# The chunked delta rule of a four-layer sequence kernel: scaling after the output projection, block placing on GpSimd, one product for the level masks

**Profiler page.** How to read it: one execution, slowest core, us unless ns; L and a number is a source line. 1 busy time by engine, 2 the same in 40 slices (tenths; PEclk the granted TensorE clock), 3 DMA queues, 4 the chain that set the end, 5 groups by cost and what they waited for, 6 DMA issues and landing times. The chain is left out here.

```text
span 8043.8 us, 271416 instructions
## 1 busy us (share of the span) xinstructions
PE 6799.7 (85%) x118712; PEld 4816.6 (60%) x118712; DVE 5751.5 (72%) x10171; ACT 3577.8 (44%) x6436; POOL 2800.7 (35%) x1921
## 2 busy tenths in 40 slices
PE   7999789999998898898998998998997798445566
PEld 3444478888886566666665665665664555345434
DVE  6666379999997786786885885885886577842366
ACT  3555245555554565564664664664664222210121
POOL 0110023332332673673773773773772000011000
PEclk8999599999999999999999999999998899555557
DMA  0000000000000321221221221221220000000000
GB/s 15 1 1 1 2 6 5 4 4 4 4 3 10 78 73 48 69 75 44 73 74 43 73 75 42 76 75 42 76 76 17 16 1 2 2 3 4 5 0 14
DMA packets 187953, 249.14 MB, mean 31 GB/s; under 512 B 58998, under 2 KB 85493, under 8 KB 185845
## 3 DMA queue, kind: packets, MB, share of 16 engines
q1 hardware_dynamic: 186740, 231.40, 11.0%
HBM read 27.84 MB, written 2.10 MB: 4 GB/s over the span
## 5 line engine op out<-in xcount | busy, mean ns | idle before, releaser
L1702 POOL TENSOR_TENSOR XNT<-XNT 128x1024 f32<-128x1024 f32 x384 | 907.0, 2362 | 317.9 <-DVE XNT L1871 312.8
L1773 PE MATMUL wa_front<-w_wqkv,wa_xT 128*128 128x512 f32 x1920 | 941.4, 614 | 30.0 <-ACT wa_qT L1766 11.1
L1705 POOL TENSOR_TENSOR XNT<-XNT,wa_rnorm 128x1024 f32<-128x1024 f32 x320 | 608.7, 1902 | 256.6 <-ACT wa_rnorm L1728 232.2
L1773 PEld LDWEIGHTS wa_front<-w_wqkv,wa_xT 128*128 128x128 f32 x1920 | 334.7, 194 | 296.6 <-issue 256.7
L1868 DVE TENSOR_TENSOR XNT<-wa_front,w_scaled 128x1024 f32<-128x1024 f32 x320 | 390.3, 1220 | 159.4 <-PE wa_front L1773 159.4
L447 PE MATMUL a0h_ring<-a0h_QT,a0h_KT 32*128 32x512 f32 (+3 forms) x1536 | 443.8, 549 | 14.4 <-ACT a0h_E L565 10.4
L565 ACT ACTIVATE a0h_E<-a0h_ring 128x512 f32<-128x512 f32 (+1 forms) x640 | 320.5, 555 | 279.9 <-PE a0h_ring L447 278.6
L1871 DVE TENSOR_TENSOR XNT<-wa_front,w_scaled 128x512 f32<-128x512 f32 x640 | 409.2, 681 | 0.0
L1878 DVE TENSOR_REDUCE wa_least<-wa_sq 128x16 f32<-128x1024 f32 x320 | 380.0, 1187 | 14.6 <-ACT wa_sq L1720 12.6
L1720 ACT ACTIVATE wa_sq<-wa_front 128x1024 f32<-128x1024 f32 x320 | 326.0, 1020 | 133.4 <-PE wa_front L1773 105.2
L1779 PEld LDWEIGHTS wa_front<-consts,XNT 128*128 128x128 f32 x2560 | 277.9, 142 | 158.4 <-POOL XNT L1705 109.5
(11 more groups left out here) (621 smaller groups left out, 17523.9 us busy)
## 6 DMA issues: line engine op xcount, KB each, us to landing
wa_v_look<-wa_v_all SPq DMA_DIRECT2D x960, 128.0 KB, 2.4
wa_v_look<-wa_v_all SPq DMA_DIRECT2D x640, 64.0 KB, 2.1
wal_v_look<-wal_v_all SPq DMA_DIRECT2D x192, 128.0 KB, 2.4
wal_v_look<-wal_v_all SPq DMA_DIRECT2D x128, 64.0 KB, 2.1
w_wqkv<-in_L_ffn_Wqkv_dram SPq DMA_DIRECT2D x6, 1024.0 KB, 6.4
w_wo<-in_L_ffn_Wo_dram SPq DMA_DIRECT2D x6, 512.0 KB, 6.9
w_wqkv<-in_L_ffn_Wqkv_dram SPq DMA_DIRECT2D x12, 256.0 KB, 7.7
f2w_raw<-in_L_ffn_w_dram SPq DMA_DIRECT2D x48, 64.0 KB, 1.9
```

The source lines that it names most:

```text
L1702: g.tensor_tensor(rot[:, at], rot[:, at], part[:, at], ALU.add).then_inc(s[summed], 1)
L1705: g.tensor_tensor(rot[:, at], rot[:, at], spread(rnorm[:, at, :], HDW), ALU.mult).then_inc(s[done], 1)
L1773: last = pe.matmul(front[:, first + i, :], x_of(which), wqkv[:, (2 * n + i) * 512:(2 * n + i + 1) * 512], start=True, stop=True)
```

**Timings so far.**

| | before |
|---|---|
| median of 3 runs | 8070.39 us (8049.4 to 8073.55) |
| profiled execution, its time | 8045.66 us |
| its span in the trace | 8043.8 us |
| PE busy | 6799.7 us, 85% |
| DVE busy | 5751.5 us, 72% |
| ACT busy | 3577.8 us, 44% |
| POOL busy | 2800.7 us, 35% |

**Computes.**

```python
beta = jax.nn.sigmoid(bb)
g = -jnp.exp(A_log) * jax.nn.softplus(aa + dt_bias)
alpha = jnp.exp(g)

def step(S, inp):
    q_t, k_t, v_t, beta_t, alpha_t = inp
    S = S * alpha_t[..., None, None]
    kv = jnp.einsum('bhk,bhkv->bhv', k_t, S)
    S = S + jnp.einsum('bhk,bhv->bhkv', k_t, (v_t - kv) * beta_t[..., None])
    o_t = jnp.einsum('bhk,bhkv->bhv', q_t, S)
    return (S, o_t)
...
S, o = lax.scan(step, S0, (qt, kt, vt, bt, at))
o = o.transpose(1, 0, 2, 3)
var = jnp.mean(jnp.square(o), axis=-1, keepdims=True)
o = o * lax.rsqrt(var + EPS) * norm_w
o = o * (z * jax.nn.sigmoid(z))
out = jnp.einsum('btv,hv->bth', o.reshape(b_, t_, VAL_DIM), out_w)
```

**Modification.** Three things change in the chunk loop. VectorE no longer multiplies y by the reciprocal root mean square of each token; the unscaled y is transposed and projected, and the factor, a number per token and batch, is applied when the projection is added to X, in four operations, one for each batch. The diagonal blocks of XT are no longer copied by VectorE in four pieces of 32 partitions; GpSimd writes the whole 128x512 tile as the product of XTc, broadcast along the row of blocks, with a block-diagonal mask. And the five level masks are applied by GpSimd in one product of 128x640 instead of one of 128x128 and one of 128x512; the product sb now comes ahead of it in GpSimd's order.

```diff
--- before.py
+++ after.py
@@ -959,10 +959,10 @@
     o, osq, y, yT, newS = (st.sb(n, four) for n in ("o", "osq", "y", "yT", "newS"))
     bank = [st.ps(f"bank{n}", (P, G, P)) for n in range(8)]
     s = st.sems("xs_ready raw_ps raw_copied conv_ready hist_kept ga_ready dt_ps E_ready sb_ready "
-                "strict_ready incl_ready gram_ps N_ready Nc_ready lev0_ready lev_ready zt_ps zt_ready t_ps T_ready "
+                "strict_ready incl_ready gram_ps N_ready Nc_ready lev_ready zt_ps zt_ready t_ps T_ready "
                 "T64a_ready T64b_ready x_ps X_ready x4_ready x5_ready x6_ready ktok_ps ktok_ready vtok_ps vtok_ready z_ps tanh_ready "
                 "gatez_ready qk_ps AT_ready kS_ps qS_ps qS_used R_ready u_ps u_ready uend_ready o_ps o_done s_ps "
-                "loaded scaled w_ps w_ready newS_ready s_used msq_ready std_ready y_ready yT_ps yT_ready out_ps added chain")
+                "loaded scaled w_ps w_ready newS_ready s_used msq_ready std_ready rstd_ready y_ready yT_ps yT_ready out_ps added chain")
     K, T0 = 0, TAPS - 1
     QC = 1
     LZ, LX, LD = 6, 6, 5
@@ -1321,20 +1321,24 @@
                     if r >= 1:
                         g.wait_ge(s["s_used"], r)
                     g.tensor_tensor(newS[:], S[:], spread(of_chunk(decays[:, 2], r), P), ALU.mult).then_inc(s["newS_ready"], 1)
+                if j is not None:
+                    if j >= 1:
+                        g.wait_ge(s["strict_ready"], j)
+                    g.tensor_tensor(sb[:], c.strict.unsqueeze(1).broadcast_to(four),
+                                    spread(of_chunk(nb_all[:], j), P), ALU.mult).then_inc(s["sb_ready"], 1)
                 if q is not None:
                     g.wait_ge(s["Nc_ready"], q + 1)
                     if q >= 1:
                         g.wait_ge(s["zt_ps"], LZ * q)
                         g.wait_ge(s["X_ready"], LD * q)
-                    g.tensor_tensor(lev[:, 0], Nc[:], small[:, 0:1, :].broadcast_to(tiny), ALU.mult).then_inc(s["lev0_ready"], 1)
-                    g.tensor_tensor(lev[:, 1:SMALL], Nc[:].unsqueeze(1).broadcast_to([P, SMALL - 1, G, 32]),
-                                    small[:, 1:SMALL, :].unsqueeze(2).broadcast_to([P, SMALL - 1, G, 32]),
+                    g.tensor_tensor(lev[:], Nc[:].unsqueeze(1).broadcast_to([P, SMALL, G, 32]),
+                                    small[:, 0:SMALL, :].unsqueeze(2).broadcast_to([P, SMALL, G, 32]),
                                     ALU.mult).then_inc(s["lev_ready"], 1)
-                if j is not None:
-                    if j >= 1:
-                        g.wait_ge(s["strict_ready"], j)
-                    g.tensor_tensor(sb[:], c.strict.unsqueeze(1).broadcast_to(four),
-                                    spread(of_chunk(nb_all[:], j), P), ALU.mult).then_inc(s["sb_ready"], 1)
+                    g.wait_ge(s["X_ready"], LD * (q + 1))
+                    g.tensor_tensor(XT[:, q % 2].rearrange("p b (k x) -> p b k x", x=32),
+                                    XTc[:].unsqueeze(2).broadcast_to([P, G, 4, 32]),
+                                    c.head_blocks.rearrange("p (k x) -> p k x", x=32).unsqueeze(1).broadcast_to([P, G, 4, 32]),
+                                    ALU.mult).then_inc(s["x4_ready"], 1)
                 if j is not None:
                     g.wait_ge(s["E_ready"], j + 1)
                     g.wait_ge(s["sb_ready"], j + 1)
@@ -1386,11 +1390,6 @@
                     v.tensor_tensor(XTc[:], bank[4][:, :, 0:32], XTc[:], ALU.add).then_inc(s["X_ready"], 1)
                     v.wait_ge(s["X_ready"], LD * q + n + 1)
                     v.transpose(flat(T[:]), flat(XTc[:])).then_inc(s["T_ready"], 1)
-
-                def place():
-                    for k in range(4):
-                        last = v.tensor_copy(XT[quarter(k), slot, :, quarter(k)], XTc[quarter(k)])
-                    last.then_inc(s["x4_ready"], 1)
 
                 if q is not None:
                     v.wait_ge(s["gram_ps"], q + 1)
@@ -1408,7 +1407,9 @@
                                     spread(of_chunk(g_all[:], j), P),
                                     ALU.mult).then_inc(s["ga_ready"], 1)
                 if q is not None:
-                    v.wait_ge(s["lev0_ready"], q + 1)
+                    v.wait_ge(s["lev_ready"], q + 1)
+                    if q >= 1:
+                        v.wait_ge(s["x4_ready"], q)
                     v.tensor_tensor(XTc[:], lev[:, 0], ident, ALU.add).then_inc(s["X_ready"], 1)
                     v.wait_ge(s["X_ready"], LD * q + 1)
                     if q >= 1:
@@ -1417,8 +1418,12 @@
                     v.transpose(flat(T[:]), flat(XTc[:])).then_inc(s["T_ready"], 1)
                 if e is not None:
                     v.wait_ge(s["out_ps"], e + 1)
+                    v.wait_ge(s["rstd_ready"], e + 1)
                     mine = X[:].rearrange("p (b t) d -> p b t d", b=G)[:, :, e % BLOCKS, :]
-                    v.tensor_tensor(mine, bank[4][:], mine, ALU.add).then_inc(s["added"], 1)
+                    for b in range(G):
+                        last = v.scalar_tensor_tensor(out=mine[:, b], in0=bank[4][:, b, :], scalar=rstd[:, b:b + 1],
+                                                      in1=mine[:, b], op0=ALU.mult, op1=ALU.add)
+                    last.then_inc(s["added"], 1)
                 if r is not None:
                     v.wait_ge(s["u_ps"], r + 1)
                     v.tensor_tensor(u[:], bank[7][:], beta, ALU.mult).then_inc(s["u_ready"], 1)
@@ -1445,12 +1450,10 @@
                 convolve(0, 1, T0)
                 if r is not None:
                     v.wait_ge(s["o_done"], r + 1)
-                    v.tensor_tensor(y[:], o[:], gatez[:, r % 2], ALU.mult)
+                    v.tensor_tensor(y[:], o[:], gatez[:, r % 2], ALU.mult).then_inc(s["y_ready"], 1)
                 grow(3)
                 convolve(1, 0, 2)
                 grow(4)
-                if q is not None:
-                    place()
                 convolve(1, 2, T0)
                 if q is not None:
                     v.wait_ge(s["x_ps"], LX * q + 5)
@@ -1468,8 +1471,7 @@
                     v.tensor_copy(XT[0:64, slot, :, 64:P], bank[4][0:64, :, 0:64]).then_inc(s["x6_ready"], 1)
                 if r is not None:
                     v.wait_ge(s["std_ready"], r + 1)
-                    chain(v.reciprocal(rstd[:], std[:]))
-                    v.tensor_tensor(y[:], y[:], spread(rstd[:], P), ALU.mult).then_inc(s["y_ready"], 1)
+                    v.reciprocal(rstd[:], std[:]).then_inc(s["rstd_ready"], 1)
             v.wait_ge(s["added"], CHUNKS)
     st.end_step()
```

**Outcome.** The kernel needs nearly the same time, 0.36% less.

| | before | after |
|---|---|---|
| median of 10 runs | 8071.24 us (8042.36 to 8077.21) | 8039.64 us (8016.15 to 8046.12) |
| ratio | | 0.9964, 95% interval 0.9954 to 0.9974 |
| profiled execution, its span | 8043.8 us | 8041.3 us |
| DVE busy | 5751.5 us | 5639.3 us |
| POOL busy | 2800.7 us | 2879.1 us |

The account below looks back on a forecast made before the run. TensorE was taken to bound the chunk loop, so only its waits could be won: 30 us on y and the placed blocks, less 10 us given back, leaves about 20 us, 8070 to 8050 us; range 8028 to 8078 us.

Parts of the forecast that it names:

- TensorE sets the pace: Chunk loop: TensorE busy 22.94 of 23.92 us a step; only its 0.98 us standing still can be won.
- The scaling takes 1494 ns because GpSimd works beside it: Scaling of y on VectorE: 1494 ns against about 690 ns for products of its size, lengthened by GpSimd.
- VectorE does some 3 us less per step: VectorE in the chunk loop: copies (1.9 us a step) and scaling go, output addition grows to 1.1 us.
- Together the two waits are 30 us: TensorE's waits that end: 12.6 us on the scaled y, 17.5 us on the placed blocks.
- A third, 10 us, is given back: Later level masks, and four additions ahead of u, uend and o, delay XTc's next growing: 10 us lost.
- The blocks will be ready: Diagonal blocks placed by idle GpSimd: its product takes about 1.3 us, in time for TensorE.
- Slower if the mask product or the addition delays T by 0.8 us a step: First or following transposed T held up in 64 steps: 51 us against 30 won, 8091 us; slower has chance 0.10.
- The sum: Whole kernel: about 20 us won, 8070 - 20 = 8050 us, a gain of 0.25%.

**Why the kernel became faster, and where the forecast was right and wrong.**

**The main cause** is where the scaling of y by the reciprocal root mean square stood in VectorE's queue, and how long it took there. It ran beside GpSimd's product newS and took 1539 ns instead of 691. TensorE waited for its result, and behind it in VectorE's order came N, the masked matrix with which the next triangular inverse begins. With the scaling moved to the output addition as the only change, the loop fell from 1491.8 to 1474.5 us. With the scaling left in place and only newS held back until it was done, so that it took 691 ns, the loop fell to 1459.1 us. With the whole change and the old product computed again at its place into an unread tile, the loop rose from 1461.8 to 1504.3 us. The second cause is the placing of the diagonal blocks by GpSimd: alone it brought 14.4 us. The masks as one product brought nothing (1.6 us more alone; within 0.5 us beside the other parts).

**Step by step.**

- *TensorE sets the pace, only the 0.98 us of a step in which it is shown idle can be won, and VectorE's saving counts only where TensorE waits.* That VectorE's load is not what counts was right, and the step won less than the 0.98 us. VectorE's load fell by 1.73 us a step and the step by 0.52 us; with placing alone, 118.9 us of copies bought 14.4 us, about the 17.5 us that TensorE had waited for them. The idle time was not a strict bound, though: of the 30.0 us, 11.8 us came out of time in which the profile shows TensorE busy. And as a way of finding the places it was too narrow: it looked at waits on the operation's own result. The unread product shows that an operation nobody waits for can cost 42.5 us, through what stands behind it: N, then ScalarE's copies, then TensorE's wait on the copy of y's transposes, yT (14.9 us before it was put in, 49.3 us with it), and on T, the transposed block that each level of the inverse multiplies by (37.5 and 50.3 us).
- *The scaling takes 1494 ns because GpSimd works beside it.* Right: with newS held back it took 691 ns. The forecast did not ask what holding newS back would bring by itself: it shortened the loop by 32.7 us, at least as much as the whole change.
- *VectorE does some 3 us less per step.* Too much: 1.73 us in the step, 1.7 us on average. The copies and the scaling went as forecast and XTc's first addition lost 1.07 us more, but ga, beside the masks, grew by 1.34 us, and the last operation of the convolution, beside the placing, from about 0.75 to 1.63 us. As the load does not set the pace, this did not show in the time.
- *Together the two waits are 30 us: 12.6 on y and 17.5 on the blocks.* This term was too small. The blocks were sized well (14.4 us alone). The wait on y was read from the matmuls' idle time, 0.18 us in the step looked at, while TensorE got past the transposes 0.40 us sooner once y was ready; the weight load ahead of it had stood still for 17.6 us in all rather than 12.6. Over 63 steps 0.40 us is an estimated 25 us. Another 0.10 us a step, which the forecast did not have, came from the earlier first T. With one addition in place of the four, so that nothing is given back for their length, the loop was 49.4 us shorter than before: that is the gross gain, where the forecast had 30.
- *A third, 10 us, is given back, by the long mask product or the longer addition.* The step is right and its size about half of what was measured: against one addition of the old length, the four cost 19.4 us. (Against the kernel before, the second T comes 0.19 us later a step, an estimated 12 us; there it was somewhat late already.) Of the two causes named only the addition was one. The masks could be put back as two products without effect (1461.3 against 1461.8 us), while one addition in place of four, without the scaling, brought the loop to 1442.4 us. The length of the four was right: 1.1 us forecast, 1.08 us measured.
- *The blocks will be ready, since GpSimd is idle and its product takes about 1.3 us.* Right: 1269 ns, and TensorE's matmuls wait for the blocks no more.
- *Slower if the mask product or the addition delays T by 0.8 us a step.* It did not come to that: 0.19 us at the second T, and the first T came sooner.
- *The sum.* 20 us were forecast, some 29 us measured on the kernel (ratio 0.9964, 0.9954 to 0.9974) and 30.0 us in the loop; the 8039.64 us lie in the forecast range. The likeliest outcome named was no change (0.48), against 0.42 for a gain of over 0.3%; the 0.36% lie on the other side of that line, with an interval (0.26% to 0.46%) that holds it. The gross gain was forecast 19 us too small, mostly by the wait on y and the earlier T's, and what is given back 9 us too small. The two errors partly cancelled: that the net came within 10 us owes something to luck.

**What a page says beside it.** In this case the scaling, a VectorE product with two SBUF operands, took 691 ns alone and 1539 when it began just behind GpSimd's newS; ga, another, took 689 ns when it began ahead of GpSimd's mask product and 2033 when it began behind it; the output addition, with one operand in PSUM, took 0.65 us beside sb as elsewhere. The Trainium skill, page "SBUF — State Buffer", section "Who interferes with whom", has it that a VectorE instruction with two SBUF inputs contends with a GpSimd instruction that reads SBUF, and one with at most one SBUF input, outside the modes that use both ports, does not. The traces agree. Of those two-port modes the page says that whoever issues first gets the shared ports for the whole instruction and the other fully blocks. The products here behave alike: ga ended 0.56 us after the mask product did (1719.51 against 1718.95), where a start blocked to the end, followed by its own 0.69 us, would give 0.69.

**Left open.** The kernel with the scaling in place and newS held back was not joined with the placing on GpSimd, so what both bring together wasn't tried. How the gain from the moved scaling divides between TensorE's direct wait for y and the earlier N is not settled either: the unread product brought the late N back, but in a kernel with the longer additions and the single mask product.

**What to carry to other kernels.**

Before moving an operation off an engine, look at why it takes as long as it does: its minimum beside its median (691 and 1539 ns here) showed a collision that one added wait removed, for 32.7 us of the loop against the 30.0 us of the whole change (in whole runs the two gains, 0.40% and 0.36%, can't be told apart). Judge an operation not only by who waits for its result but also by what stands behind it in its engine's queue. When work leaves an engine, look at what then meets what: ga grew from 689 to 2033 ns without being touched. And size a wait of TensorE by the distance between the starts of its groups, since idle time of matmuls that follow a weight load shows less than half of it here (0.18 against 0.40 us).

**What the runs showed of the hardware.**

Collisions between VectorE and GpSimd can lengthen either side; in each pair looked at here it was the operation that began second. The scaling began 0.06 us behind newS and took 1539 ns, while newS took its usual 1050. ga began 0.13 us ahead of GpSimd's first mask product and took 689 ns, while that product took 852 (454 at the shortest); 0.16 us behind the single mask product, ga took 2033 ns. GpSimd's Estrict, untouched by the change, took 1267 ns before and 1717 ns after, when it ran beside the end of a convolution operation of VectorE. The STREAM_TRANSPOSE of T (128x128), which has one SBUF operand, was never lengthened: 311 to 316 ns in every kernel here, though some ran beside products of GpSimd. And removing work from a collision moved it to the next pair: XTc's first addition went from 1347 to 278 ns, and ga in front of it from 689 to 2033.
